# Building the count table of a graph network: rows of destinations picked by products with one-hots instead of indirect reads

## The chip, the cores and the metric

The kernel runs on one core of one Trainium2 chip. The metric is the device time of one execution in microseconds. Three runs of the kernel before took 2031.22, 2030.61 and 2039.32 us; the median is 2031.22 us.

## The reference, cut to what matters

A graph of 3125 nodes with 96 features and 53125 edges, sorted by destination, goes through four layers (two normalised hops, two edge convolutions with a maximum, sixteen hops with teleport, two graph convolutions). Every hop is a sum over edges:

```python
src = jnp.concatenate([_s, _d, _loop]); dst = jnp.concatenate([_d, _s, _loop])
_o = jnp.argsort(dst, stable=True); src = src[_o]; dst = dst[_o]
...
def hop(h):
    return jax.ops.segment_sum(norm[:, None] * h[src], dst, num_segments=N)
```

The kernel does a hop as a matrix product with a table of counts: how often each source stands at each destination. That table is the same for all hops and is built once, at the start, from `src` and `dst`.

## The kernel before, in words

`build_counts` (from L205) builds the table; a barrier of all engines stands behind it, and everything else follows. The edges lie in 125 partition rows of 425 (`di`, `si`). Node destinations are grouped in 625 windows of 5; the edges of a window are one run of the sorted list, read as up to 125 consecutive edge values. The work ahead of the table goes by these steps:

- ACT and SP load `dst` and `src` (L307, L308, L397, L398) and ACT the last destination of each partition row (`pv`, L401), which the segment mask needs.
- DVE makes the identities and a triangle (L528 to L531), then `below` (L539): for each of 640 window starts, is it above the first destination of partition row p? PE sums this over p (L444), and DVE gets from it, for each window, the partition row `at_row` in which its first edge lies (L542 to L545).
- POOL reads those rows of `dst` from DRAM, 128 at a time, with five indirect DMAs (L359). ACT counts with a sum of signs how many values of such a row lie below the window's start (L408), and DVE turns that into the first edge `begin` (L554).
- Meanwhile DVE works out three values of each edge, `ev` (L546 to L550); ACT stores them to DRAM (L421). SP has stored padding behind them (L316).
- POOL reads the 625 windows of edge values with five more indirect DMAs (L364). PE turns window group 0 (L458 to L463), ACT copies the keys (L414, L415), and DVE makes the one-hots of 25 tiles (L593), which PE multiplies into the table (L483).

Each engine runs its own list in the order in which the code stands, with semaphores between them. Three orders matter: POOL issues all five row reads ahead of the first window read; DVE's first one-hot waits for the keys and for `asked`, which POOL gives after its fifth window read (`v.wait_ge(s_asked, 1)`); SP stores the 625 window starts one value at a time (L323) once all `begin` are there.

Of the kernel before, what the change touches and what calls it, by code (L numbers as in the profile page):

```python
# [15 lines left out]
F16 = mybir.dt.float16  # L16
BF16 = mybir.dt.bfloat16
I32 = mybir.dt.int32
ALU = mybir.AluOpType
# [4 lines left out]
P = 125  # L24
# [180 lines left out]
def build_counts(c, src, dst, xs, x):  # L205
# [3 lines left out]
    with ExitStack() as st:  # L209
# [5 lines left out]
        def spare(k, cols, dt, rows=P, skip=0):  # L215
# [16 lines left out]
        pv, pvf, first = sb("pv", [P, 1], I32), sb("pvf", [P, 1]), sb("first", [P, 1])  # L232
        at_row, at_row_i = sb("at_row", [Q, GN]), sb("at_row_i", [Q, GN], I32)
        lo_dst, sign_sum, begin = sb("lo_dst", [Q, GN]), sb("sign_sum", [Q, GN]), sb("begin", [Q, GN], I32)
# [11 lines left out]
        rows = table[:, 11:11 + GN, SPARE:SPARE + 3 * WIN].rearrange("p g (e a) -> p g e a", a=3)  # L246
        dst_row = [spare(16 + g, C, I32, Q) for g in range(GN)]
        signs = [spare(16 + g, C, F16, Q, 2 * C) for g in range(GN)]
# [22 lines left out]
            sem(f"b_{n}") for n in ("pv", "zero", "ids", "lane", "ident", "below", "count", "at_row", "signs", "begin", "ch", "pad"))  # L271
        s_row, s_win = ([sem(f"b_{n}{g}") for g in range(GN)] for n in ("row", "win"))
        (s_turned, s_keys, s_hot, s_pe, s_flush, s_digit, s_by_f, s_idx, s_idx_out, s_ceil, s_clear) = (
# [30 lines left out]
        with nc.Block() as block:  # L304
            @block.sync
            def _(sp):
                sp.dma_start(di[0:WHOLE, :], dst_v[0:WHOLE, :]).then_inc(s_dst, 16)  # L307
                sp.dma_start(si[WHOLE:P, :], src_v[WHOLE:P, :]).then_inc(s_src, 16)  # L308
                sp.wait_ge(s_zero, 1)
                for i in range(GT):  # L310
                    n = min(CH, E // ET - i * CH)
                    sp.dma_start(by_tile[0:n, i, :], src[i * CH * ET:(i * CH + n) * ET].rearrange("(t p) -> t p", p=ET)).then_inc(s_cols, 16)
                sp.dma_start(by_tile[E // ET % CH:E // ET % CH + 1, GT - 1, 0:E % ET],
                             src[E // ET * ET:E].rearrange("(o p) -> o p", o=1)).then_inc(s_cols, 16)
                sp.wait_ge(s_pad, 1)
                sp.dma_start(ev_flat[3 * E:3 * E + P * PADS].rearrange("(p c) -> p c", p=P), pad).then_inc(s_padded, 16)  # L316
                sp.wait_ge(s_src16, 1)
                sp.dma_start(c["src_d"][:, 0:E].rearrange("o (p c) -> (o p) c", p=P), src16).then_inc(s_stored, 16)
                sp.wait_ge(s_mask, 1)
                sp.dma_start(c["mask_d"][:, 0:E].rearrange("o (p c) -> (o p) c", p=P), mask).then_inc(s_stored, 16)  # L320
                sp.wait_ge(s_begin, GN)
                with nc.allow_non_contiguous_dma(reason="the starts of the windows, single values"):
                    sp.dma_start(c["start_d"].rearrange("o (g q) -> (o q) g", q=Q), begin[:, :]).then_inc(s_put, 16)  # L323
                sp.wait_ge(s_put, 16)
                sp.dma_start(start[:, 0:NW], c["start_d"][:, 0:NW]).then_inc(s_got, 16)
                sp.dma_start(xs[:, :, :], node_view(x)).then_inc(s_x, 16)
                sp.wait_ge(s_ceil, 6)

                def on_window(r, t, j, n, m):
                    sp.wait_ge(s_added, m + 1)  # L330
                    sp.sem_inc(s_gate, 1)
                    begins = sp.value_load(start[0:1, bass.ds(n, 1)], min_val=0, max_val=E)
                    sp.dma_start(win[:, :], c["ev_d"][bass.ds(begins + (r * WIN + WIN), WIN), :]).then_inc(s_load, 16)
                rounds_and_windows(sp, on_window)
                sp.wait_ge(s_stored, 32)
                sp.wait_ge(s_x, 16)

            @block.gpsimd
            def _(pool):
# [3 lines left out]
                          allow_small_or_imprecise_dtypes=True).then_inc(s_lane, 1)  # L343
                pool.memset(pv[:, :], -1).then_inc(s_pv, 1)
                pool.iota(edge_dst, pattern=[[W, GN * Q]], base=0, channel_multiplier=0,
                          allow_small_or_imprecise_dtypes=True).then_inc(s_ids, 1)
# [10 lines left out]

                def row(g):
                    pool.indirect_dma_start(out=dst_row[g], out_offset=None, in_=dst_v,  # L359
                                            in_offset=bass.IndirectOffsetOnAxis(ap=at_row_i[:, g:g + 1], axis=0)).then_inc(s_row[g], 16)  # L360

                def window(g):
# [3 lines left out]

                pool.wait_ge(s_at_row, 1)
                for g in range(GN):
                    row(g)
                pool.wait_ge(s_edges, 32)  # L370
# [25 lines left out]
            def _(act):  # L396
                act.dma_start(di[WHOLE:P, :], dst_v[WHOLE:P, :]).then_inc(s_dst, 16)  # L397
                act.dma_start(si[0:WHOLE, :], src_v[0:WHOLE, :]).then_inc(s_src, 16)  # L398
                act.wait_ge(s_pv, 1)
                with nc.allow_non_contiguous_dma(reason="the last dst of each partition, single values"):  # L400
                    act.dma_start(pv[1:P, 0:1], dst_v[0:P - 1, C - 1:C]).then_inc(s_prev, 16)  # L401
# [3 lines left out]
                def signs_of(g):  # L405

                    act.wait_ge(s_row[g], 16)
                    act.activation(signs[g], dst_row[g], ACT.Sign, scale=-1.0, bias=lo_dst[:, g:g + 1],  # L408
                                   accum_out=sign_sum[:, g:g + 1]).then_inc(s_signs, 1)

                def keys_of(g):
# [3 lines left out]
                    act.copy(within[:, gs], ps_key[0:WIN, 2 * Q:3 * Q]).then_inc(s_keys, 1)  # L415

                act.wait_ge(s_src, 32)
                act.copy(srcf, si).then_inc(s_srcf, 1)
                act.wait_ge(s_ev, 1)
                for ps in (slice(0, WHOLE), slice(WHOLE, P)):  # L420
                    act.dma_start(ev_flat[0:3 * E].rearrange("(p c) -> p c", p=P)[ps, :],  # L421
                                  ev[ps, :, :].rearrange("p c a -> p (c a)")).then_inc(s_edges, 16)
                act.wait_ge(s_less, 1)
# [17 lines left out]
            def _(pe):  # L441
                pe.wait_ge(s_below, 1)
                for g in range(GN):
                    last = pe.matmul(ps_misc[0:Q, g:g + 1], below[:, g * Q:(g + 1) * Q], ones[:, 0:1], start=True, stop=True)  # L444
                last.then_inc(s_count, 1)
                pe.wait_ge(s_ident, 1)
                pe.wait_ge(s_by_f, 1)
# [26 lines left out]

                turn(0)
                for t in range(T):
                    pe.wait_ge(s_hot, t + 1)
# [36 lines left out]
            def _(v):  # L514
                ch = Chain(v, s_ch)

                def tile_of(out, a, size):

                    ch(v.tensor_scalar(out, a, float(size // 2), 1.0 / size, ALU.subtract, ALU.mult))
                    ch(v.tensor_scalar(out, out, MAGIC, MAGIC, ALU.add, ALU.subtract))  # L520

                v.memset(ones[:, :], 1.0)
                v.memset(minus[:, 0, :], -float(T))
                v.memset(minus[:, 1, :], -1.0)
                v.memset(start[:, NW:NW + 1], E)
                v.memset(at[:, :, N:ATW], 0.0)
                v.wait_ge(s_lane, 2)
                ch(v.tensor_scalar(ident[:, :], lane[:, :], row_no[:, :], None, ALU.is_equal))  # L528
# [3 lines left out]
                v.wait_ge(s_tri, 1)  # L532
                v.wait_ge(s_ids, 3)
                v.tensor_scalar(lo_dst[:, :], lo_dst[:, :], 0.5, None, ALU.subtract).then_inc(s_less, 1)
                v.sem_inc(s_ident, 1)

                v.wait_ge(s_dst, 32)
                ch(v.tensor_copy(first[:, :], di[:, 0:1]))
                v.tensor_scalar(below, edge_dst, first[:, :], None, ALU.is_gt).then_inc(s_below, 1)  # L539
                ch(v.tensor_copy(dstf, di))  # L540
                v.wait_ge(s_count, 1)
                ch(v.tensor_scalar(at_row[:, :], ps_misc[0:Q, 0:GN], 1.0, 0.0, ALU.subtract, ALU.max))  # L542
                v.tensor_copy(at_row_i[:, :], at_row[:, :]).then_inc(s_at_row, 1)
                v.wait_ge(s_at_row, 1)
                ch(v.tensor_scalar(at_row[:, :], at_row[:, :], float(C), C / 2.0, ALU.mult, ALU.add))  # L545
                v.tensor_scalar(ev[:, :, 2], dstf, float(SRC_MID), None, ALU.subtract)  # L546
                v.wait_ge(s_srcf, 1)
                tile_of(tmp, srcf, P)
                v.tensor_copy(ev[:, :, 1], tmp)
                v.scalar_tensor_tensor(ev[:, :, 0], tmp, -float(P), srcf, ALU.mult, ALU.add).then_inc(s_ev, 1)  # L550

# [7 lines left out]
                v.tensor_scalar(src16, srcf, float(SRC_MID), None, ALU.subtract).then_inc(s_src16, 1)  # L559
                begin_of(1)  # L560
                v.wait_ge(s_prev, 16)
                ch(v.tensor_copy(pvf[:, :], pv[:, :]))
# [1356 lines left out]
```

## Time and profile before

| | |
|---|---|
| median of three runs | 2031.22 us (2030.61 to 2039.32) |
| profiled execution, from first to last instruction | 2239.9 us |
| first one-hot of the table starts on DVE | 20.55 us |
| last one-hot starts on DVE | 110.17 us |
| busy share of PE / DVE / ACT / POOL | 90% / 56% / 30% / 34% |

The page gives the profiled execution as its span of 2239.9 us alone; no time around it is shown. It is 208.7 us longer than the median of the runs, so differences are read in it and carried over to the median. Times in rows are from the start of the span. A row of the timeline has the start, the duration, the engine, the line, the operation and what it reads and writes; the bracket is the engine's idle time before it and what ended that. Names: `counts` stands for everything that lies in the unused end of the table (`di`, `si`, `ev`, `below` and others), `misc_ps`, `key_ps` and `count_ps` are banks of PE's results, `edge_values` is the edge values in DRAM.

### The profile page before, as it was taken

The page shows a single profiled execution, that of the slowest core. Times are in us where ns is not written, and L with a number is a line of the kernel's source. Part 1 is how long each engine was busy: PE and PEld are TensorE (multiplying, and loading weights), DVE is VectorE, ACT ScalarE, POOL GpSimd, SP SyncE. Part 2 cuts the span into 40 slices and gives each one's busy share as a digit, 9 for nine tenths or more (in the row PEclk, how much of TensorE's full clock was granted, in tenths as well). Part 3 has the DMA queues.
Part 4 walks back from the last instruction along what each step waited for, and adds up shares of the span by engine and source line. Part 5 has one row for each costly group of instructions (what it writes and reads, how often), then busy time and mean ns, then how long its engine had stood idle before and what let it go on. Part 6 is the DMA issues. An engine that isn't in the chain of part 4 may idle for free. (4 is left out here: it accounts for less than half of the span.)

```text
span 2239.9 us, 56134 instructions
## 1 busy us (share of the span) xinstructions
PE 2018.3 (90%) x23489; PEld 1907.0 (85%) x23489; DVE 1244.8 (56%) x3485; ACT 673.7 (30%) x1939; POOL 761.8 (34%) x762
## 2 busy tenths in 40 slices
PE   4599689899998679989898799999999999999998
PEld 3589588788887568877787799999999999999988
DVE  8946466666665356666666644444444444444645
ACT  6834222222222112222222333333333333333434
POOL 2558366666666366666666300000000000000000
PEclk9999899999999789999999899999999999999999
DMA  3068445555555445555555300000000000000000
GB/s 77 1 192 223 117 120 143 141 137 142 139 144 133 107 108 138 140 133 144 139 140 135 97 2 2 2 2 2 2 2 2 2 2 2 2 2 2 2 2 23
DMA packets 157812, 170.30 MB, mean 76 GB/s; under 512 B 40369, under 2 KB 146284, under 8 KB 157557
## 3 DMA queue, kind: packets, MB, share of 16 engines
q1 hardware_dynamic: 105165, 90.68, 15.4%
q0 software_dynamic: 20464, 32.18, 7.6%
q10 hardware_dynamic: 31928, 43.84, 5.5%
q8 instruction: 184, 3.01, 0.6%
q14 instruction: 71, 0.58, 0.1%
HBM read 100.90 MB, written 65.69 MB: 74 GB/s over the span
## 5 line engine op out<-in xcount | busy, mean ns | idle before, releaser
L1469 PE MATMUL c_taken<-rows,conv_hot 125*128 125x192 f16 x6500 | 645.3, 252 | 97.5 <-issue 90.1
L1420 POOL DMA_INDIRECT conv_rows<-messages,idx_all x572 | 580.8, 1015 | 364.2 <-issue 129.8
L1469 PEld LDWEIGHTS c_taken<-rows,conv_hot 125*128 125x128 f16 x6500 | 546.5, 100 | 160.9 <-issue 150.1
L1720 PE MATMUL l_ps<-rows,counts 125*128 125x192 f16 x5625 | 466.2, 246 | 0.0
L1720 PEld LDWEIGHTS l_ps<-rows,counts 125*128 125x128 f16 x5625 | 464.1, 98 | 0.0
L1534 DVE TENSOR_SCALAR conv_hot<-head_offset_srcs 125x640 f16<-125x640 f16 x1300 | 348.4, 327 | 184.5 <-DMA c_mask<-segment_mask 69.3
L1720 PE MATMUL l_ps<-conv_rows,counts 125*128 125x192 f16 x5000 | 414.0, 246 | 0.8 <-DVE conv_rows L1865 0.8
L1720 PEld LDWEIGHTS l_ps<-conv_rows,counts 125*128 125x128 f16 x5000 | 412.6, 98 | 1.0 <-DVE conv_rows L1865 1.0
L1544 DVE TENSOR_TENSOR_SCAN c_scanned<-c_mask,c_scanned,c_msg 96x512 f32<-96x512 bf16 x208 | 265.1, 1274 | 173.2 <-remote 81.7
L1856 DVE SCALAR_TENSOR_TENSOR l_uf<-l_ps,l_cf,l_wide 125x96 f32<-125x96 f32 x400 | 127.3, 318 | 318.5 <-ACT l_wide L1791 318.5
L1597 ACT ACTIVATE c_back<-c_tr 128x384 f32<-128x384 f32 x208 | 101.9, 490 | 507.4 <-PE c_tr L1493 190.7
L1791 ACT ACTIVATE l_wide<-l_ps,l_cl 125x96 f32<-125x96 f32 x400 | 135.6, 339 | 295.0 <-PE l_ps L1720 285.8
L1493 PE MATMUL c_tr<-ident,c_scanned 96*128 96x96 f32 x832 | 108.4, 250 | 17.3 <-issue 8.7
L1458 PE MATMUL c_msg<-ident,conv_rows 128*96 128x128 f16 x728 | 112.6, 222 | 4.5 <-issue 4.4
L1457 PE MATMUL c_msg<-ident,conv_rows 128*96 128x128 f16 x728 | 112.4, 222 | 1.8 <-issue 1.6
L1862 DVE TENSOR_TENSOR l_uf<-l_uf,l_wide 125x96 f32<-125x96 f32 x400 | 103.3, 258 | 13.6
L1458 PEld LDWEIGHTS c_msg<-ident,conv_rows 128*96 128x96 f16 x728 | 86.0, 125 | 25.4 <-issue 6.6
L1493 PEld LDWEIGHTS c_tr<-ident,c_scanned 96*128 96x128 f32 x832 | 83.2, 143 | 20.7 <-issue 11.3
L1795 ACT ACTIVATE conv_rows<-l_uf 125x96 f16<-125x96 f32 x200 | 56.6, 283 | 135.8 <-DVE l_uf L1862 135.8
L1457 PEld LDWEIGHTS c_msg<-ident,conv_rows 128*96 128x96 f16 x728 | 88.3, 126 | 3.5 <-issue 3.5
L1865 DVE SCALAR_TENSOR_TENSOR conv_rows<-conv_rows,l_uf 125x96 f16<-125x96 f16 x200 | 51.7, 258 | 70.0 <-ACT conv_rows L1795 70.0
L1589 ACT ACTIVATE conv_rows<-c_taken 128x384 f16<-128x384 f32 x104 | 42.7, 411 | 153.5 <-PE c_taken L1469 104.5
(297 smaller groups left out, 1772.6 us busy)
## 6 DMA issues: line engine op xcount, KB each, us to landing
running_max<-c_back ACTq DMA_DIRECT2D x208, 192.0 KB
c_attr<-attr_halves SPq DMA_DIRECT2D x206, 128.0 KB
c_mask<-segment_mask SPq DMA_DIRECT2D x206, 96.0 KB
conv_rows<-messages,idx_all POOLq DMA_INDIRECT x572
head_srcs<-sources SPq DMA_DIRECT2D x50, 160.0 KB
l0a_raw<-in_ea_t SPq DMA_DIRECT2D x50, 132.8 KB, 3.2
attr_halves<-l0a_hi SPq DMA_DIRECT2D x50, 132.8 KB, 3.3
attr_halves<-l0a_lo SPq DMA_DIRECT2D x50, 132.8 KB, 3.3
```

Source lines behind the costliest of these rows:

```text
L1420: pool.indirect_dma_start(out=gat[:, i % 2, j, :], out_offset=None, in_=c["y_d"], in_offset=bass.IndirectOffsetOnAxis(ap=idx_all[:, i * IT ...
L1457: pe.matmul(to, row[:, 0:F], ident16[:, :], start=False, stop=False)
L1458: last = pe.matmul(to, row[:, F:2 * F], ident16[:, :], start=False, stop=(j == GT - 1))
L1469: return pe.matmul(acc[:, (NB * i + j // 2) % ACCS, j % 2 * (2 * F):(j % 2 + 1) * (2 * F)], hot[:, slot + k, j * ET:(j + 1) * ET], y[:, t, :],
L1493: last = pe.transpose(tr[0:ET, g % 2, j * F:(j + 1) * F], scanned[0:F, g % 2, j * ET:(j + 1) * ET], ident[0:F, 0:F])
L1534: last = v.tensor_scalar(hot[:, SLOTS[h % len(SLOTS)] + k, :], off[:, :], float(t * P - SRC_MID), None, ALU.is_equal)
L1544: v.tensor_tensor_scan(scanned[0:F, k, :], mk[:, n % AHEAD, :], msg[0:F, k, :], scanned[0:F, 1 - k, GW - 1:GW], ALU.add, ALU.max).then_inc ...
L1597: act.activation(back[:, g % 2, :], tr[0:ET, g % 2, 0:GT * F], ACT.Copy, scale=1.0 / YS).then_inc(s_back, 1)
L1720: return pe.matmul(ps[:, bank, at_col:at_col + 2 * F], at[:, k, t * P:t * P + 128], u[hop % 2][:, k, :], start=(k == 0 and at_col == 0), s ...
L1791: act.activation(clo[:, b, :], result(hop, t, 1), ACT.Copy, scale=(cl if hop < count else cl_next)[:, t:t + 1]).then_inc(s_clo, 1)
L1856: v.scalar_tensor_tensor(uf[:, t, :], result(hop, t, 0), (cf if hop < count else cf_next)[:, t:t + 1], clo[:, b, :], ALU.mult, ALU.add).th ...
L1862: v.tensor_tensor(uf[:, t, :], uf[:, t, :], xa[:, t, :], ALU.add).then_inc(s_uf, 1)
```

## The change

The row reads from DRAM go. A second comparison gives DVE, for each window and partition row, whether the window's first edge lies in that row (`in_row`, a one-hot up to its sign); PE multiplies it with the destination column of `ev`, so that the picked rows appear in `count_ps`, and ACT takes the signs from there. For that comparison ACT loads one more column: the first destination of the next partition row (`after`). The destination column of `ev` is made by ACT, its tile column too; DVE's identities, triangle and float copy of `dst` come after the edge values instead of before; the store of the edge values moves from ACT's queue to SP's, ahead of the padding's.

```diff
@@ SP
+                sp.wait_ge(s_ev, 2)
+                for ps in (slice(0, WHOLE), slice(WHOLE, P)):
+                    sp.dma_start(ev_flat[0:3 * E]...[ps, :], ev[ps, :, :]...).then_inc(s_edges, 16)
                 sp.wait_ge(s_pad, 1)
@@ POOL
+                pool.memset(after[:, :], 2 * N).then_inc(s_pv, 1)
-                pool.wait_ge(s_at_row, 1)
-                for g in range(GN):
-                    row(g)
                 pool.wait_ge(s_edges, 32)
@@ ACT
-                act.wait_ge(s_pv, 1)
+                act.wait_ge(s_pv, 2)
+                    act.dma_start(after[0:P - 1, 0:1], dst_v[1:P, 0:1]).then_inc(s_after, 16)
                     act.dma_start(pv[1:P, 0:1], dst_v[0:P - 1, C - 1:C]).then_inc(s_prev, 16)
-                    act.wait_ge(s_row[g], 16)
-                    act.activation(signs[g], dst_row[g], ACT.Sign, scale=-1.0, bias=lo_dst[:, g:g + 1],
+                    act.wait_ge(s_rows, g + 1)
+                    act.activation(signs[g], ring[0:Q, g, 0:C], ACT.Sign, bias=lo_dst[:, g:g + 1],
+                act.wait_ge(s_mid, 1)
+                act.wait_ge(s_dst, 32)
+                act.activation(ev[:, :, 2], di, ACT.Identity, bias=mid[:, 0:1]).then_inc(s_ev2, 1)
                 act.wait_ge(s_src, 32)
                 act.copy(srcf, si).then_inc(s_srcf, 1)
-                act.wait_ge(s_ev, 1)
-                for ps in (slice(0, WHOLE), slice(WHOLE, P)):
-                    act.dma_start(ev_flat[0:3 * E]...[ps, :], ev[ps, :, :]...).then_inc(s_edges, 16)
+                act.wait_ge(s_tmp, 1)
+                act.copy(ev[:, :, 1], tmp).then_inc(s_ev, 1)
@@ PE
+                pe.wait_ge(s_in_row, 1)
+                pe.wait_ge(s_ev2, 1)
+                for g in range(GN):
+                    pe.matmul(ring[0:Q, g, 0:C], in_row[:, g * Q:(g + 1) * Q], ev[:, :, 2], start=True, stop=True).then_inc(s_rows, 1)
                 turn(0)
+                pe.wait_ge(s_signs, GN)
@@ DVE
+                v.wait_ge(s_after, 16)
+                v.tensor_copy(after_f[:, :], after[:, :])
...
                 v.tensor_scalar(below, edge_dst, first[:, :], None, ALU.is_gt).then_inc(s_below, 1)
+                v.wait_ge(s_below, 1)
+                v.scalar_tensor_tensor(in_row, edge_dst, after_f[:, :], below, ALU.is_gt, ALU.subtract).then_inc(s_in_row, 1)
+                v.wait_ge(s_srcf, 1)
+                tile_of(tmp, srcf, P)
+                v.sem_inc(s_tmp, 1)
+                v.scalar_tensor_tensor(ev[:, :, 0], tmp, -float(P), srcf, ALU.mult, ALU.add).then_inc(s_ev, 1)
...
```

DVE, from its first wait at the start of the program, before (`b_at_row_i` is the index of the row reads, `counts` in L539 is `below`):

```order
L528 TENSOR_SCALAR ident<-b_lane,b_row_no 128x128 [waits b_lane]
L529 CAST ident<-ident 128x128 [waits b_ch]
L530 TENSOR_SCALAR b_ident<-ident 128x128
L531 TENSOR_SCALAR b_tri<-b_lane,b_row_no 125x125
L534 TENSOR_SCALAR b_lo_dst<-b_lo_dst 128x5 [waits b_ids,b_tri]
L538 CAST b_first<-counts 125x1 [waits b_dst]
L539 TENSOR_SCALAR counts<-counts,b_first 125x640 [waits b_ch]
L540 CAST counts<-counts 125x425
L542 TENSOR_SCALAR b_at_row<-misc_ps 128x5 [waits b_count,b_ch]
L543 CAST b_at_row_i<-b_at_row 128x5 [waits b_ch]
```

The same place in the changed program (L541 is `below`, L543 `in_row`, L526 to L547 the edge values):

```order
L537 CAST b_after_f<-b_after 125x1 [waits b_after,b_ids]
L539 CAST b_first<-counts 125x1 [waits b_dst]
L540 MEMSET b_first 1x1 [waits b_ch]
L541 TENSOR_SCALAR counts<-counts,b_first 125x640 [waits b_ch]
L543 SCALAR_TENSOR_TENSOR counts<-counts,b_after_f 125x640 [waits b_below]
L526 TENSOR_SCALAR counts<-counts 125x425 [waits b_srcf]
L527 TENSOR_SCALAR counts<-counts 125x425 [waits b_ch]
L547 SCALAR_TENSOR_TENSOR counts<-counts 125x425 [waits b_ch]
L549 TENSOR_SCALAR b_lo_dst<-b_lo_dst 128x5 [waits b_ids]
L551 TENSOR_SCALAR b_at_row<-misc_ps 128x5 [waits b_count]
L552 TENSOR_SCALAR b_at_row<-b_at_row 128x5 [waits b_ch]
L554 TENSOR_SCALAR ident<-b_lane,b_row_no 128x128 [waits b_lane,b_ch]
```

The identities went behind the edge values, and DVE's first wait is now for the loaded column `after`. SP's queue, from the loads by tile on, before:

```order
L312 DMA counts<-in_src 103x128
L313 DMA counts<-in_src 1x5
L316 DMA edge_values<-counts 125x1281 [waits b_pad]
L318 DMA sources<-counts 125x425 [waits b_src16]
L320 DMA segment_mask<-counts 125x425 [waits b_mask]
L323 DMA window_starts<-b_begin 128x5x1 [waits b_begin]
```

And in the changed program:

```order
L314 DMA counts<-in_src 103x128
L315 DMA counts<-in_src 1x5
L319 DMA edge_values<-counts 112x1275 [waits b_ev]
L319 DMA edge_values<-counts 13x1275
L322 DMA edge_values<-counts 125x1281 [waits b_pad]
L324 DMA sources<-counts 125x425 [waits b_src16]
```

The two stores of the edge values, which stood on ACT's queue, now stand on SP's between the loads by tile and the padding; what follows keeps its order.

## Rows read from the trace of the kernel before

**Rows 1.** DVE in three stretches: columns are busy us and (x instructions) by engine.
```profile
0.00:20.55 20.55, 2.68 (x15) 1.77 (x15) 11.14 (x33) 6.39 (x15) 14.33 (x25) 1.00 0.60 143
20.55:111.95 91.40, 54.02 (x817) 48.11 (x817) 91.40 (x60) 76.05 (x158) 29.63 (x1) 0.94 0.09 16
```

**Rows 2.** Timeline of PE and DVE from the first window's landing on.
```profile
18.19 0.37 PE L458 MATMUL key_ps<-ident,counts 128*125 128x128 f16 x1 [3.85 <-DMA counts<-edge_values,b_begin]
...
20.55 1.83 DVE L593 TENSOR_TENSOR b_low<-b_lane,rows 125x3200 f16<-125x3200 f16 x1 [2.63 <-ACT counts L415]
```

**Rows 3.** Timeline of POOL: row reads (L359), then window reads (L364).
```profile
6.79 1.36 POOL L359 DMA_INDIRECT counts<-in_dst,b_at_row_i  x1 [2.18 <-DVE b_at_row_i L543]
8.45 1.43 POOL L359 DMA_INDIRECT counts<-in_dst,b_at_row_i  x1 [0.30 <-issue]
...
12.68 1.00 POOL L359 DMA_INDIRECT counts<-in_dst,b_at_row_i  x1 [0.30 <-issue]
13.98 0.95 POOL L364 DMA_INDIRECT counts<-edge_values,b_begin  x1 [0.30 <-issue]
15.23 0.94 POOL L364 DMA_INDIRECT counts<-edge_values,b_begin  x1 [0.30 <-issue]
...
18.98 0.95 POOL L364 DMA_INDIRECT counts<-edge_values,b_begin  x1 [0.30 <-issue]
```

**Rows 4.** Timeline of ACT and SP's queue: loads, stores, first signs.
```profile
1.79 0.34 ACTq L401 DMA_DIRECT2D b_pv<-in_dst  x1
4.05 0.55 ACT L418 CAST counts<-counts 125x425 f32<-125x425 int32 x1 [0.40 <-DMA counts<-in_src]
9.19 0.86 ACTq L421 DMA_DIRECT2D edge_values<-counts  x2
11.95 0.65 ACT L408 ACTIVATE counts<-counts,b_lo_dst 128x425 f16<-128x425 int32 x1 [7.35 <-DMA counts<-in_dst,b_at_row_i]
...
17.45 0.41 SPq L323 DMA_DIRECT2D window_starts<-b_begin  x1
```

**Rows 5.** Timeline of DVE ahead of the one-hots.
```profile
1.92 2.58 DVE L529 CAST ident<-ident 128x128 f16<-128x128 f32 x1
4.49 0.27 DVE L531 TENSOR_SCALAR b_tri<-b_lane,b_row_no 125x125 f32<-125x125 f16 x1
4.92 0.15 DVE L538 CAST b_first<-counts 125x1 f32<-125x1 int32 x1
5.11 0.55 DVE L539 TENSOR_SCALAR counts<-counts,b_first 125x640 f16<-125x640 f32 x1
7.10 0.37 DVE L519 TENSOR_SCALAR counts<-counts 125x425 f32<-125x425 f32 x1
8.32 0.84 DVE L550 SCALAR_TENSOR_TENSOR counts<-counts 125x425 f16<-125x425 f32 x1
12.72 0.21 DVE L554 TENSOR_SCALAR b_begin<-b_sign_sum,b_at_row 128x1 int32<-128x1 f32 x1 [3.56 <-issue]
15.37 0.39 DVE L565 TENSOR_SCALAR counts<-counts 125x425 bf16<-125x425 f32 x1
```

**Rows 6.** DMA queues: packets, MB, share; 4.0:4.4, 12.4:13.0, 15.0:18.0, 18.0:19.6 in order.
```profile
q10 hardware_dynamic: 60, 0.00, 8.4%
...
q10 hardware_dynamic: 11, 0.01, 5.9%
...
q0 software_dynamic: 125, 0.29, 32.7%
...
q0 software_dynamic: 74, 0.17, 131.3%
```

**Rows 7.** DMA issues: KB each, median us from issue to landing.
```profile
window_starts<-b_begin SPq DMA_DIRECT2D x1, 2.5 KB, 9.8
counts<-edge_values,b_begin POOLq DMA_INDIRECT x5, 9.5
```

More of the change, by code:

```diff
@@ L232, in build_counts @@
         pv, pvf, first = sb("pv", [P, 1], I32), sb("pvf", [P, 1]), sb("first", [P, 1])
-        at_row, at_row_i = sb("at_row", [Q, GN]), sb("at_row_i", [Q, GN], I32)
+        after, after_f, mid = sb("after", [P, 1], I32), sb("after_f", [P, 1]), sb("mid", [P, 1])
+        at_row = sb("at_row", [Q, GN])
         lo_dst, sign_sum, begin = sb("lo_dst", [Q, GN]), sb("sign_sum", [Q, GN]), sb("begin", [Q, GN], I32)
@@ L246, in build_counts @@
         rows = table[:, 11:11 + GN, SPARE:SPARE + 3 * WIN].rearrange("p g (e a) -> p g e a", a=3)
-        dst_row = [spare(16 + g, C, I32, Q) for g in range(GN)]
+        in_row = spare(16, GN * Q, F16)
         signs = [spare(16 + g, C, F16, Q, 2 * C) for g in range(GN)]
@@ L271, in build_counts @@
             sem(f"b_{n}") for n in ("pv", "zero", "ids", "lane", "ident", "below", "count", "at_row", "signs", "begin", "ch", "pad"))
-        s_row, s_win = ([sem(f"b_{n}{g}") for g in range(GN)] for n in ("row", "win"))
+        s_win = [sem(f"b_win{g}") for g in range(GN)]
+        s_after, s_mid, s_ev2, s_tmp, s_rows, s_in_row = (sem(f"b_{n}") for n in ("after", "mid", "ev2", "tmp", "rows", "in_row"))
         (s_turned, s_keys, s_hot, s_pe, s_flush, s_digit, s_by_f, s_idx, s_idx_out, s_ceil, s_clear) = (
@@ L314, in _ @@
                              src[E // ET * ET:E].rearrange("(o p) -> o p", o=1)).then_inc(s_cols, 16)
+                sp.wait_ge(s_ev, 2)
+                for ps in (slice(0, WHOLE), slice(WHOLE, P)):
+                    sp.dma_start(ev_flat[0:3 * E].rearrange("(p c) -> p c", p=P)[ps, :],
+                                 ev[ps, :, :].rearrange("p c a -> p (c a)")).then_inc(s_edges, 16)
                 sp.wait_ge(s_pad, 1)
@@ L356, in _ @@
                 pool.memset(tile_f[:, T - 1:T], 1.0).then_inc(s_clear, 1)
-                def row(g):
-                    pool.indirect_dma_start(out=dst_row[g], out_offset=None, in_=dst_v,
-                                            in_offset=bass.IndirectOffsetOnAxis(ap=at_row_i[:, g:g + 1], axis=0)).then_inc(s_row[g], 16)
                 def window(g):
@@ L398, in _ @@
                 act.dma_start(si[0:WHOLE, :], src_v[0:WHOLE, :]).then_inc(s_src, 16)
-                act.wait_ge(s_pv, 1)
-                with nc.allow_non_contiguous_dma(reason="the last dst of each partition, single values"):
+                act.wait_ge(s_pv, 2)
+                with nc.allow_non_contiguous_dma(reason="the last dst of each partition and the first of the next, single values"):
+                    act.dma_start(after[0:P - 1, 0:1], dst_v[1:P, 0:1]).then_inc(s_after, 16)
                     act.dma_start(pv[1:P, 0:1], dst_v[0:P - 1, C - 1:C]).then_inc(s_prev, 16)
@@ L415, in keys_of @@
                     act.copy(within[:, gs], ps_key[0:WIN, 2 * Q:3 * Q]).then_inc(s_keys, 1)
+                act.wait_ge(s_mid, 1)
+                act.wait_ge(s_dst, 32)
+                act.activation(ev[:, :, 2], di, ACT.Identity, bias=mid[:, 0:1]).then_inc(s_ev2, 1)
                 act.wait_ge(s_src, 32)
                 act.copy(srcf, si).then_inc(s_srcf, 1)
-                act.wait_ge(s_ev, 1)
-                for ps in (slice(0, WHOLE), slice(WHOLE, P)):
-                    act.dma_start(ev_flat[0:3 * E].rearrange("(p c) -> p c", p=P)[ps, :],
-                                  ev[ps, :, :].rearrange("p c a -> p (c a)")).then_inc(s_edges, 16)
+                act.wait_ge(s_tmp, 1)
+                act.copy(ev[:, :, 1], tmp).then_inc(s_ev, 1)
                 act.wait_ge(s_less, 1)
@@ L520, in tile_of @@
                     ch(v.tensor_scalar(out, out, MAGIC, MAGIC, ALU.add, ALU.subtract))
+                v.memset(mid[:, :], -float(SRC_MID)).then_inc(s_mid, 1)
                 v.memset(ones[:, :], 1.0)
@@ L526, in _ @@
                 v.memset(at[:, :, N:ATW], 0.0)
+                v.wait_ge(s_ids, 1)
+                v.wait_ge(s_after, 16)
+                v.tensor_copy(after_f[:, :], after[:, :])
+                v.wait_ge(s_dst, 32)
+                ch(v.tensor_copy(first[:, :], di[:, 0:1]))
+                ch(v.memset(first[0:1, :], -1.0))
+                v.tensor_scalar(below, edge_dst, first[:, :], None, ALU.is_gt).then_inc(s_below, 1)
+                v.wait_ge(s_below, 1)
[4 more added lines that the diff above has]
+                v.scalar_tensor_tensor(ev[:, :, 0], tmp, -float(P), srcf, ALU.mult, ALU.add).then_inc(s_ev, 1)
+                v.wait_ge(s_ids, 3)
+                v.tensor_scalar(lo_dst[:, :], lo_dst[:, :], SRC_MID + 0.5, None, ALU.subtract).then_inc(s_less, 1)
+                v.wait_ge(s_count, 1)
+                ch(v.tensor_scalar(at_row[:, :], ps_misc[0:Q, 0:GN], 1.0, 0.0, ALU.subtract, ALU.max))
+                ch(v.tensor_scalar(at_row[:, :], at_row[:, :], float(C), C / 2.0, ALU.mult, ALU.add))
                 v.wait_ge(s_lane, 2)
@@ L532, in _ @@
                 v.wait_ge(s_tri, 1)
-                v.wait_ge(s_ids, 3)
-                v.tensor_scalar(lo_dst[:, :], lo_dst[:, :], 0.5, None, ALU.subtract).then_inc(s_less, 1)
                 v.sem_inc(s_ident, 1)
[L537 to L550, printed above, removed]
+                v.tensor_copy(dstf, di).then_inc(s_at_row, 1)
                 def begin_of(g):
@@ L560, in _ @@
                 begin_of(1)
+                v.wait_ge(s_at_row, 1)
                 v.wait_ge(s_prev, 16)
```

## The prediction

> **What bounds the kernel now.** I read the page first: the profiled execution spans 2239.9 us, and the change touches only the building of the count table, so I went to the first 120 us. The busy times by stretch come next [rows 1]: from 20.55 to 111.95 us DVE is busy 91.40 of 91.40 us. It makes one-hots without a gap, and whatever PE, ACT or a DMA does in that stretch hides behind it; what follows stands behind a barrier and moves with its end. So the change is worth what it moves the first one-hot, at 20.55 us, and nothing else. Backwards from there, in the timelines: DVE waited 2.63 us for the keys that ACT copies, and PE had waited for the first window read, which was there at 18.19 [rows 2]. POOL issued that read at 13.98, straight behind the fifth row read of 12.68 [rows 3]; the 0.30 us ahead of it is POOL's own dispatch. The row reads began at 6.79 and fed ACT's first sign only at 11.95, after 7.35 us of idleness [rows 4]. The chain before is thus: `below` (5.11) [rows 5], row index, five row reads on POOL, window read, keys, one-hots. The stores of the edge values, issued at 9.19 [rows 4], are nearly as late: ACT's queue still moves 11 packets between 12.4 and 13.0 [rows 6] and none from 13.0 to 13.2. So when the row reads go, the edge values' store is late next.
>
> **The change part by part.** I call the issue of the first window read W; it is 13.98 before. After the change it needs `begin` of group 0 and the stored edge values.
>
> The new load. DVE's first wait is now for `after`, 124 single values in the place on ACT's queue where `pv` stood (issue at 1.79 [rows 4]). With `pv` there, that queue moves 60 packets between 4.0 and 4.4 [rows 6] and none from 4.4 to 4.7, so I take 4.5 for the landing; no earlier than 4.1, since the sources ahead of it on that queue released ACT at 4.05 [rows 4], no later than 4.9. Before, DVE had the identities in that time (L529 alone spans 2.58 us from 1.92) and came to `first` at 4.92 [rows 5]. Moving the identities away therefore gains little by itself: the wait for `after` stands where they stood, and `pv`, now behind it, is not needed before the mask.
>
> DVE to the edge values. Three small instructions of about 0.2 us each with their waits (4.92 to 5.11 is one such step [rows 5]) make 0.5, so `below` starts at 5.0 and ends 0.55 later [rows 5], at 5.6 with its wait. `in_row` is not in the trace: at least 0.55, as L539 of the same 640 columns, at most 0.84 x 640 / 425 = 1.26, as L550 with its two tensors [rows 5]; I take 0.9, which is nearer the middle, since L550 ran beside a row read of POOL: 6.5. The tile steps are two of L519's 0.37 and two waits, 0.8: 7.3. The last value is L550's 0.84: 8.15; ACT's copy of the tile column, 0.55 as L418 [rows 4], runs beside it. Before, the edge values were ready at 8.32 + 0.84 = 9.16 [rows 5]. The cast of the tile column, the destination column and the conversion of `dst` left this stretch of DVE, `in_row` entered it: 1.0 us earlier in all.
>
> The store. SP issues it at 8.2; its queue has nothing waiting ahead, the padding and the stores of sources and mask now wait behind it, and only the fifth window read needs the padding, 5 us after W. Before, the store took from 9.19 to about 13.0, 3.8 us, with five row reads on the same DMA engines. These go. A floor is the 2.6 us that `pv` took from 1.79 to 4.4; I take 3.2, between the two: landed at 11.4, and with POOL's 0.30 [rows 3] W = 11.7. The ends together give W from 10.4 to 13.0.
>
> `begin` of group 0. The five products replace 5.2 us (6.79 to 11.95 [rows 3, 4]) by something unseen in the trace. A product of 128 columns spans 0.37 us [rows 2], so one of 425 columns takes at most 1.2, and the first ends by 7.8. ACT starts signs behind its tile copy and DVE's `lo_dst`, at 8.4; about 0.85 later group 0 has its sum. DVE meanwhile has the row arithmetic and the identities: four instructions of 0.27 each, as L531 [rows 5], and a cast, so `begin` follows at about 10.2, 1.2 us ahead of the stored values. That is the cover of the whole row picking, of the signs and of the moved identities: they cost nothing as long as they stay within it.
>
> From W to the first one-hot. Before, 20.55 - 13.98 = 6.57 us: 4.2 until the window is there (18.19 [rows 2]), 2.4 for turning and keys. DVE also waits for `asked`, after five window reads: 18.98 + 0.95 - 13.98 = 5.95 [rows 3], which does not shrink if the window lands sooner. So 6.0 is the least; I take the measured 6.57. The other four windows have slack: group 1 is turned after PE's second tile, some 9 us later. PE's new wait for all signs is over at about 12.
>
> The sum: first one-hot at 11.7 + 6.57 = 18.3 instead of 20.55, 2.3 us less. The profiled execution goes from 2239.9 to 2237.6 us; it is 208.7 us longer than the median of the runs, but this stretch is a chain of latencies, so I carry the 2.3 us over whole: 2031.2 - 2.3 = 2028.9 us.
>
> **The rivals.** First, slower: the starts' store catches the first window. SP writes 640 single values once all `begin` are there; it was issued at 17.45, 3.5 us after W [rows 3, 4], and took 9.8 us [rows 7]. While it is going on, window reads crawl: between 15.0 and 18.0 POOL's queue moved 125 packets in 32.7% of 16 engines' 3 us, 0.13 us each; between 18.0 and 19.6 its 74 packets took 131.3% of 1.6 us, 0.45 each [rows 6]; reads issued from 15.23 on took 9.5 us at the median of those with a landing [rows 7], against 4.2 for the first. After the change the last `begin` comes at about 13.2 (10.2 and some 3 us of the same DVE instructions that stood from 12.72 to 17.45, without their waits for rows), so the starts go out 1.5 us behind W instead of 3.5. If the first window's packets are still under way, it lands after 9.5 us: 11.7 + 9.5 + 2.4 = 23.6, 3.0 us later than before, 2034.2 us. It loses against before from a delay of 2.3 us on. Against it: the row reads' packets no longer stand ahead of the window's. Chance 0.20. The Trainium skill (DMA: Bandwidth & Descriptors, Specifications) says that transfers below 512 B are done as read-modify-write; the 9.8 us for 2.5 KB agrees with a dear small write.
>
> Second, the identities stall again. L529 spanned 2.58 us while POOL filled memory [rows 5]; if that repeats, `begin` of group 0 comes at 12.8, W at 13.1, the first one-hot at 19.7: 0.9 us gained, 2030.3 us. POOL's fills are over by then; 0.10.
>
> Third, POOL's issues are slowed by DVE. The first two row reads took 1.36 and 1.43 instead of 0.95 [rows 3], beside DVE's float instructions of 7.10 to 9.16 [rows 5]. If that hits the first two window reads, `asked` comes at W + 5.95 + 0.41 + 0.48 = W + 6.84, which replaces 6.57: 2.0 us gained, 2029.2 us. Against it: the read of 15.23 took 0.94 [rows 3] though DVE's L565 stands in it [rows 5]. Chance 0.10. The Trainium skill (SBUF — State Buffer, Who interferes with whom) has it that DVE in a two-port mode and GpSimd exclude each other on a shared pair of ports, so that one fully blocks; the 2.58 us of L529 agrees, the 0.94 us does not.
>
> Fourth, all ends are good: W at 10.4 and 6.0 from there, the first one-hot at 16.4, 4.2 us gained, 2027.0 us. 0.15. That the change doesn't do what it says has no room: the row reads are gone from POOL's list.
>
> **How the numbers follow.** The forecast has 0.45, the rivals 0.20, 0.10, 0.10 and 0.15. The likeliest case is 2028.9, its own range 2027.5 to 2030.5. The range for all is 2026 to 2035: the cases reach from 2027.0 to 2034.2, and the runs shown of before lie up to 8.7 us apart. A measurement of this kernel can tell about 0.5%, 10 us, from no change; every case lies within it, since the whole stretch ahead of the first one-hot is 20.55 us and no rival moves it by more than 4.2. So 0.94 for no change, 0.03 for faster and 0.03 for slower, for something that no row shows.
>
> **What would show it.** In the profile after: the first one-hot near 18.3; `below` near 5.0, straight behind the landing of `after`; the stores on SP's queue near 8.2; the first window read near 11.7 with POOL waiting for the store and not for `begin`; DVE without gaps for 91.4 us from there. It is wrong if the first one-hot waits for a window that takes over 5 us, if `begin` is the last to come, or if DVE pauses among the one-hots because PE waits for a later window.

## The result and the profile after

The changed kernel is slower: 2039.28 us (median of 20 runs) against 2031.18 us (20 runs) of the kernel before; the ratio is 1.0033 with a 95% interval of 1.0022 to 1.0044, that is 6.7 us (4.5 to 8.9) of 2031.18; the two medians lie 8.1 us apart. The forecast was 2028.9 us and the range ended at 2035.

The timeline of the changed kernel, picked rows of ACT's, SP's, POOL's, PE's and DVE's lists in order of time (they answer to [rows 2 to 5]):

```profile
5.05 0.15 DVE L537 CAST b_after_f<-b_after 125x1 f32<-125x1 int32 x1 [3.75 <-DMA b_after<-in_dst]
6.00 0.89 DVE L543 SCALAR_TENSOR_TENSOR counts<-counts,b_after_f 125x640 f16<-125x640 f32 x1
8.66 0.77 SPq L319 DMA_DIRECT2D edge_values<-counts  x2
10.25 0.21 DVE L564 TENSOR_SCALAR b_begin<-b_sign_sum,b_at_row 128x1 int32<-128x1 f32 x1
11.58 1.32 POOL L367 DMA_INDIRECT counts<-edge_values,b_begin  x1 [6.97 <-DMA edge_values<-counts]
12.78 0.41 SPq L329 DMA_DIRECT2D window_starts<-b_begin  x1
...
25.73 0.37 PE L464 MATMUL key_ps<-ident,counts 128*125 128x128 f16 x1 [13.87 <-DMA counts<-edge_values,b_begin]
28.09 1.83 DVE L604 TENSOR_TENSOR b_low<-b_lane,rows 125x3200 f16<-125x3200 f16 x1 [14.85 <-ACT counts L416]
```

The reader sees the chain of the forecast up to 11.58, and then a hole: the first window read, issued 2.4 us earlier than before, has its data only at 25.73, 14.1 us later instead of 4.2. The first one-hot starts at 28.09 instead of 20.55, 7.5 us late. SP's store of the 640 window starts (the 625 and the fill of the last group), issued at 12.78, lands 13.1 us later, at 25.88, close to the read:

```profile
window_starts<-b_begin SPq DMA_DIRECT2D x1, 2.5 KB, 13.1
```

Behind the first one-hot the stretch of DVE is as before, as the busy times show (columns as in [rows 1]):

```profile
28.09:119.48 91.39, 55.39 (x817) 49.51 (x817) 91.39 (x60) 76.14 (x158) 29.64 (x1) 0.93 0.05 14
```

DVE is again busy without a gap, so the 7.5 us move the end of the stretch whole; they lie within the interval of the measured difference.

The spans, 2239.9 and 2038.1 us, must not be compared: the profiled execution of before was longer than any of its runs. The page's group of the convolution's products shows where, first before, then after:

```profile
L1469 PE MATMUL c_taken<-rows,conv_hot 125*128 125x192 f16 x6500 | 645.3, 252 | 97.5 <-issue 90.1
```
```profile
L1480 PE MATMUL c_taken<-rows,conv_hot 125*128 125x192 f16 x6500 | 572.2, 246 | 0.9 <-DVE conv_hot L1545 0.9
```

From the first to the last of these products it is 985.8 us before and 781.1 after. Nearly all of the excess thus lay in the edge convolutions, far behind the table.

### The profile page after: what moved, and what is told of

The parts are those of the page before. It is cut to its first block and busy times, and to the rows that moved or that the text cites. A ratio compares the mean times of both kernels' runs of the same rounds, so it can differ in the third digit from the quotient of the medians.

```text
span 2038.1 us, 56149 instructions
## 1 busy us (share of the span) xinstructions
PE 1933.1 (95%) x23494; PEld 1889.5 (93%) x23494; DVE 1270.2 (62%) x3486; ACT 676.5 (33%) x1941; POOL 729.2 (36%) x758
## 5 line engine op out<-in xcount | busy, mean ns | idle before, releaser
L1431 POOL DMA_INDIRECT conv_rows<-messages,idx_all x572 | 553.3, 967 | 206.7 <-issue 139.5
L1480 PE MATMUL c_taken<-rows,conv_hot 125*128 125x192 f16 x6500 | 572.2, 246 | 0.9 <-DVE conv_hot L1545 0.9
L1480 PEld LDWEIGHTS c_taken<-rows,conv_hot 125*128 125x128 f16 x6500 | 536.4, 98 | 1.6 <-DVE conv_hot L1545 1.3
L1545 DVE TENSOR_SCALAR conv_hot<-head_offset_srcs 125x640 f16<-125x640 f16 x1300 | 379.1, 347 | 84.8 <-PE c_taken L1480 71.2
L1468 PE MATMUL c_msg<-ident,conv_rows 128*96 128x128 f16 x728 | 108.9, 218 | 1.3 <-DMA conv_rows<-messages,idx_all 1.2
L1469 PE MATMUL c_msg<-ident,conv_rows 128*96 128x128 f16 x728 | 108.9, 219 | 0.0
L1504 PE MATMUL c_tr<-ident,c_scanned 96*128 96x96 f32 x832 | 103.8, 246 | 4.4 <-DVE c_scanned L1555 4.4
L1469 PEld LDWEIGHTS c_msg<-ident,conv_rows 128*96 128x96 f16 x728 | 83.8, 122 | 19.5
L1806 ACT ACTIVATE rows<-l_uf 125x96 f16<-125x96 f32 x175 | 49.5, 283 | 118.5 <-DVE l_uf L1873 118.5
L1468 PEld LDWEIGHTS c_msg<-ident,conv_rows 128*96 128x96 f16 x728 | 86.1, 123 | 2.2 <-DMA conv_rows<-messages,idx_all 2.2
```

The costliest lines, as they stand in the source:

```text
L1431: pool.indirect_dma_start(out=gat[:, i % 2, j, :], out_offset=None, in_=c["y_d"], in_offset=bass.IndirectOffsetOnAxis(ap=idx_all[:, i * IT ...
L1468: pe.matmul(to, row[:, 0:F], ident16[:, :], start=False, stop=False)
L1469: last = pe.matmul(to, row[:, F:2 * F], ident16[:, :], start=False, stop=(j == GT - 1))
L1480: return pe.matmul(acc[:, (NB * i + j // 2) % ACCS, j % 2 * (2 * F):(j % 2 + 1) * (2 * F)], hot[:, slot + k, j * ET:(j + 1) * ET], y[:, t, :],
L1504: last = pe.transpose(tr[0:ET, g % 2, j * F:(j + 1) * F], scanned[0:F, g % 2, j * ET:(j + 1) * ET], ident[0:F, 0:F])
L1545: last = v.tensor_scalar(hot[:, SLOTS[h % len(SLOTS)] + k, :], off[:, :], float(t * P - SRC_MID), None, ALU.is_equal)
```

## The experiments

**Theory 1**: SP's store of the 640 window starts, one value each, now goes out 1.2 us behind the first window read instead of 3.5, and while these writes are under way, reads crawl. **Theory 2**: the window read waits for the stores of padding, sources and mask. **Theory 3**: rows read just after they were written are slow.

**1. Starts stored last.** In the changed kernel:

```diff
                 sp.wait_ge(s_begin, GN)
+                for g in range(GN):
+                    sp.wait_ge(s_win[g], 16)
```

> The changed kernel, but SP stores the window starts only when all five window reads have landed. Theory 1 (the 640 single values on their way to DRAM hold up the first window's read, which took 14.1 us instead of 4.2): the first window lands within 5 us of its issue, the first one-hot starts at 17.5 to 18.5 us (28.09 in the changed kernel, 20.55 before), the time is 2028 to 2030 us, ratio to before 0.9985 to 0.9992. Theory 2 (the window read waits for the stores of padding, sources and mask, which now share the DMA engines with it): the first one-hot stays at 26 to 28.5 us and the ratio at 1.003. Theory 3 (rows of edge values read right after they were written are slow): as theory 2.

The timeline of this run:

```profile
11.46 1.28 POOL L369 DMA_INDIRECT counts<-edge_values,b_begin  x1 [6.85 <-DMA edge_values<-counts]
17.23 0.37 PE L466 MATMUL key_ps<-ident,counts 128*125 128x128 f16 x1 [5.53 <-DMA counts<-edge_values,b_begin]
19.34 0.41 SPq L331 DMA_DIRECT2D window_starts<-b_begin  x1
19.59 1.82 DVE L606 TENSOR_TENSOR b_low<-b_lane,rows 125x3200 f16<-125x3200 f16 x1 [6.51 <-ACT counts L418]
```

The window lands in 5.8 us and the first one-hot moves from 28.09 to 19.59. The ratio is 0.9993 (0.9979 to 1.0008): the slowdown is gone. Theories 2 and 3 can't be the cause of these 8.5 us. But 5.8 is more than the 5 us that theory 1 allowed, and 19.59 is 1.1 us behind its latest one-hot. POOL's queue between 15.8 and 17.4, first in the changed kernel, then here (packets, MB, share of 16 engines):

```profile
q0 software_dynamic: 41, 0.09, 64.1%
```
```profile
q0 software_dynamic: 92, 0.22, 50.2%
```

64.1% of 16 engines' 1.6 us over 41 packets is 0.40 us each; without the starts it is 0.14.

**2. Padding stored first**, ahead of SP's wait for the edge values, the starts as in the changed kernel:

```diff
+                sp.wait_ge(s_pad, 1)
+                sp.dma_start(ev_flat[3 * E:3 * E + P * PADS].rearrange("(p c) -> p c", p=P), pad).then_inc(s_padded, 16)
                 sp.wait_ge(s_ev, 2)
...
-                sp.wait_ge(s_pad, 1)
-                sp.dma_start(ev_flat[3 * E:3 * E + P * PADS].rearrange("(p c) -> p c", p=P), pad).then_inc(s_padded, 16)
                 sp.wait_ge(s_src16, 1)
```

> The changed kernel, but SP stores the padding ahead of its wait for the edge values, as the kernel before did. Theory 1: the first window still lands over 10 us after its issue, the first one-hot starts at 26 to 30 us, ratio to before about 1.003. Theory 2: the window lands within 6 us, first one-hot near 19 us, ratio below 1.000. Theory 3: as theory 1.

The starts were issued at 11.85, the first window landed 10.5 us after its issue at 12.63, the first one-hot started at 25.50, and the ratio is 1.0029 (1.0012 to 1.0046). Theory 2 falls as the main cause. The one-hot came half a microsecond ahead of what was expected; the stores of the edge values, behind the padding, landed 4.6 us after their issue instead of 2.6, so that the read went out 1 us later.

**3. The kernel before, starts stored last** (the edit of the first experiment).

> The kernel before, but SP stores the window starts only when all five window reads have landed. Theory 1: the first window of before was already there when the starts went out, so the first one-hot stays within 0.5 us of 20.55 us; the reads of the fourth and fifth window, which took 9.7 and 9.2 us, land in about 5; the time is unchanged within 1.5 us. Theories 2 and 3: nothing changes, the later window reads included.

First one-hot at 19.99 us, the reads' median landing 3.1 us, ratio 0.9990 (0.9973 to 1.0008). Without the starts the first window lands in 3.6 us instead of 4.2, and the one-hot comes 0.56 us sooner, just past the 0.5 that were allowed: before, the first window was nearly clear of the starts.

**4. The kernel before with a second store of single values**, of a tile of 640 values to a DRAM tensor of its own:

```diff
+                sp.wait_ge(s_begin, 2)
+                    sp.dma_start(c["decoy_d"].rearrange("o (g q) -> (o q) g", q=Q), lo_dst[:, :]).then_inc(s_decoy, 16)
                 sp.wait_ge(s_mask, 1)
```

> The kernel before with a second store of 640 single values to a DRAM tensor of its own, issued by SP behind the second begin, about 0.7 us after the first window read; its result is not used. Theory 1: the first window read takes 8 to 15 us instead of 4.2, the first one-hot starts at 24 to 31 us, the time is 4 to 10 us longer (ratio 1.002 to 1.005). Theories 2 and 3: the first one-hot within 0.5 us of 20.55 us, ratio 1.000.

Issues between 13.5 and 15 us, with KB and us to landing:

```profile
counts<-edge_values,b_begin POOLq DMA_INDIRECT x1, 12.1
second_starts<-b_lo_dst SPq DMA_DIRECT2D x1, 2.5 KB, 10.8
```

SP issues the second store at 14.24, 0.3 us behind the first window read. The first one-hot starts at 28.47, ratio 1.0049 (1.0032 to 1.0067). The one store reproduces the loss in a kernel that has nothing of the change. With the first experiment this shows theory 1.

A first window that meets such a store is there about when the store has landed (issue and time to landing added): at 25.73 against 25.88 in the changed kernel, 23.14 against 22.85 in the second experiment, 26.11 against 25.04 here. So the landing goes with the end of the store, and the price with the store's own duration.

**5 to 8. What the remaining 1.1 us of the first experiment are, and what in the store hurts.** The fifth cuts the padding's store in 112 and 13 rows, the seventh puts the stores of sources and mask behind the starts, the eighth does both, all with the starts last. The fifth and the seventh against the changed kernel, without the wait lines of the first experiment and POOL's wait for both parts of the padding:

```diff
-                sp.dma_start(ev_flat[3 * E:3 * E + P * PADS].rearrange("(p c) -> p c", p=P), pad).then_inc(s_padded, 16)
+                for ps in (slice(0, WHOLE), slice(WHOLE, P)):
+                    sp.dma_start(ev_flat[3 * E:3 * E + P * PADS].rearrange("(p c) -> p c", p=P)[ps, :], pad[ps, :]).then_inc(s_padded, 16)
```
```diff
+                    sp.dma_start(c["start_d"].rearrange("o (g q) -> (o q) g", q=Q), begin[:, :]).then_inc(s_put, 16)
                 sp.wait_ge(s_src16, 1)
...
                 sp.dma_start(c["mask_d"][:, 0:E].rearrange("o (p c) -> (o p) c", p=P), mask).then_inc(s_stored, 16)
-                sp.wait_ge(s_begin, GN)
-                with nc.allow_non_contiguous_dma(reason="the starts of the windows, single values"):
-                    sp.dma_start(c["start_d"].rearrange("o (g q) -> (o q) g", q=Q), begin[:, :]).then_inc(s_put, 16)
```

The sixth asks what in the starts' store hurts. Against the fourth:

```diff
-                    sp.dma_start(c["decoy_d"].rearrange("o (g q) -> (o q) g", q=Q), lo_dst[:, :]).then_inc(s_decoy, 16)
+                    sp.dma_start(c["decoy_d"].rearrange("o (q g) -> (o q) g", q=Q), lo_dst[:, :]).then_inc(s_decoy, 16)
```

That makes 128 runs of 20 bytes of it.

> The kernel of the first experiment (starts stored last) with the padding's store cut in 112 and 13 partition rows, as the stores of the edge values are. Of the first experiment's one-hot at 19.59 us, some 1.5 us are open: its first window took 5.8 us where that of before with the starts last took 3.6. Theory 2a (the padding's packets, on few DMA engines, delay the window's): the window lands in 4 to 4.5 us, first one-hot at 18.0 to 18.6 us. Theory 2b (sources' and mask's stores delay it): no change, 19.4 to 19.8. Theory 2c (POOL's first indirect DMA of a program costs more, whichever it is): no change, 19.4 to 19.8.

> The kernel of the first experiment with the stores of sources and mask behind that of the starts. Theory 2b: the window lands in 4 to 4.5 us, first one-hot at 18.0 to 18.6 us. Theories 2a and 2c: 19.4 to 19.8 us.

> The changed kernel with the starts stored last, the padding's store split and the sources and mask behind. If theories 2a and 2b each hold in part: window in 3.6 to 4.2 us, first one-hot at 17.5 to 18.2 us, ratio to before 0.9982 to 0.9995. If 2c alone holds: first one-hot at 19.2 to 19.8 us, ratio 0.999 to 1.000.

> As the fourth experiment (before with a second store of 2560 bytes behind the second begin), but the 640 values lie in DRAM as 128 runs of 20 bytes, not as 640 single values. Theory 1a (it is the number of small writes that counts): the first window takes under 7 us (12.2 in the fourth), first one-hot at 20.3 to 23 us. Theory 1b (any store of below 512 bytes to DRAM does it, or bytes to one place): as the fourth, one-hot at 27 to 29 us.

First one-hots of the fifth, the seventh and the eighth:

```profile
17.26 1.83 DVE L607 TENSOR_TENSOR b_low<-b_lane,rows 125x3200 f16<-125x3200 f16 x1 [4.95 <-ACT counts L419]
```
```profile
17.07 1.83 DVE L606 TENSOR_TENSOR b_low<-b_lane,rows 125x3200 f16<-125x3200 f16 x1 [4.02 <-ACT counts L418]
```
```profile
16.56 1.87 DVE L607 TENSOR_TENSOR b_low<-b_lane,rows 125x3200 f16<-125x3200 f16 x1 [3.70 <-ACT counts L419]
16.58 0.94 POOL L370 DMA_INDIRECT counts<-edge_values,b_begin  x1 [0.30 <-issue]
...
31.87 1.83 DVE L607 TENSOR_TENSOR b_low<-b_lane,rows 125x3200 f16<-125x3200 f16 x1 [1.39 <-PE count_ps L493]
```

The first one-hots come 2.3 and 2.5 us ahead of the first experiment's 19.59 with one measure each, more than expected; the window lands in 4.1, 3.4 and 2.9 us instead of 5.8. In the fifth 0.6 us of the gain are not the padding's: there DVE's wait for `after` ended at 4.12 instead of 4.88, ahead of any store of SP's that was moved, and the read went out sooner by 0.6. In the landing alone theories 2a and 2b still both hold, with 1.7 and 2.4 us, and 2c falls. The stores of padding, sources and mask thus delay the read, by up to 2.9 us together. The fifth and the seventh ran once each. The eighth starts its one-hots 4.0 us ahead of before; its time is 2030.10 against 2030.76 us, ratio 0.9993 (0.9978 to 1.0009), so a gain can't be told from none. It also loses 1.4 us again at 31.87, where DVE waits for PE, and the seventh 0.4 us at 31.32; the tenth, with the same stores but the starts earlier, has no such gap. In the eighth ACT had stood 2.19 us just before, for something that the profile doesn't name; the cause stays open.

The sixth, issues between 14 and 15.2 us:

```profile
counts<-edge_values,b_begin POOLq DMA_INDIRECT x1, 5.0
second_starts<-b_lo_dst SPq DMA_DIRECT2D x1, 2.5 KB, 4.7
```

The same 2560 bytes in 20-byte runs took 4.7 us instead of 10.8 and held the window at 5.0 instead of 12.1; again the read lands with the store, at 19.42 against 19.22. First one-hot 21.79, ratio 1.0003 (0.9987 to 1.0020). Theory 1a holds as far as the bytes go: they are the same, so the price is not theirs. That it is the number of writes is not shown by itself, as their length and which values lie side by side changed with it.

**9. The kernel before with the stores of the seventh experiment**, and **10. the eighth with the starts behind the first window alone**:

```diff
-                for g in range(GN):
-                    sp.wait_ge(s_win[g], 16)
+                sp.wait_ge(s_win[0], 16)
```

> The kernel before with the starts stored when all windows have landed and the stores of sources and mask behind that; its row reads stay. It gives what the change itself is worth once no store disturbs the first window. Theory: POOL is held by the row reads until 13.7 us whatever the stores do, so the first window read is issued at 13.9 to 14.1 us, lands in about 3 us, and the first one-hot starts at 19.2 to 20.0 us, 2.6 to 3.4 us behind the 16.56 us of the eighth experiment. Rival (the row picking by products is worth nothing in itself, the gain of the eighth experiment is the stores'): first one-hot at 16.5 to 18 us. Time within 0.1% of before.

> The kernel of the eighth experiment, but SP stores the starts as soon as the first window read alone has landed. Theory 1, with slack for the later windows: the first one-hot stays at 16.3 to 17.0 us, the later windows take 8 to 14 us each, and DVE still has no gap among the one-hots, so the end of the last one-hot is 91.4 us behind the start of the first. If the later windows have no slack: gaps of 1 us or more among DVE's first ten one-hots.

First one-hots of the ninth, and of the tenth with its last:

```profile
13.91 0.94 POOL L366 DMA_INDIRECT counts<-edge_values,b_begin  x1 [0.30 <-issue]
...
19.07 1.84 DVE L595 TENSOR_TENSOR b_low<-b_lane,rows 125x3200 f16<-125x3200 f16 x1 [1.69 <-ACT counts L417]
```
```profile
16.48 1.82 DVE L606 TENSOR_TENSOR b_low<-b_lane,rows 125x3200 f16<-125x3200 f16 x1 [3.65 <-ACT counts L418]
16.54 2.58 POOL L369 DMA_INDIRECT counts<-edge_values,b_begin  x1 [0.30 <-issue]
...
106.10 1.78 DVE L606 TENSOR_TENSOR b_hot<-b_lane,rows 125x3150 f16<-125x3150 f16 x1
```

With SP's stores out of the way the row reads still hold POOL to 13.91, and the first one-hot comes at 19.07 (a little ahead of the expected 19.2), 2.0 us behind the seventh and 2.5 behind the eighth; its time gives a ratio of 0.9993 (0.9971 to 1.0015) to before. That is the change by itself: with the padding's store ahead, as in the ninth, the window takes 2.8 us, as in the eighth (2.9), so the 2.5 are the cleaner difference. In the tenth the starts leave at 14.15; the second read, issued at 12.78, still lands in 2.5 us, which was not expected, the third and the fifth take 11.3 and 10.8, and DVE has no gap: from 16.48 to 106.10 is 89.6 us, as in [rows 1, 2] from 20.55 to 110.17. The later windows have slack. Its single run took 2027.88 us; one run does not tell a gain from before, whose runs beside it took 2030.05 to 2042.80.

## Why the prediction was wrong

- *What bounds the kernel*: held. DVE is gapless behind the first one-hot, in the changed kernel for 91.39 us, and the time followed the first one-hot: 7.5 us late in the profile, 6.7 measured (4.5 to 8.9).
- *The new load, DVE to the edge values, the store*: held within 0.6 us a step. `after` let DVE start at 5.05 (4.5 forecast), `in_row` took 0.89 (0.9), the stores were issued at 8.66 (8.2) and landed sooner (2.6 us, the floor, not 3.2), so W was 11.58 (11.7). POOL waited for the store, not for `begin`. That W is so near is in part luck: `after` came later than the latest time given, 4.9, and the late issue (0.5 us) and the shorter store (0.6) cancel. In the seven profiles that have `after`, DVE's wait for it ends anywhere from 4.12 to 5.05.
- *`begin` of group 0*: 10.25 (10.2). No stall of the identities: L555 took 0.23 us. The second rival did not come.
- *From W to the first one-hot*: this step failed. The prediction took "the measured 6.57"; it was 16.51, as the landing took 14.1 us and not 4.2. The duration was copied from a place where the starts went out 3.5 us behind the read to one where they went out 1.2 us behind it.
- *The first rival* named this mechanism and its place, gave it 0.20 and priced it at 23.6 us; it was 28.09. Its landing of 9.5 us came from the fourth and fifth read of before, issued at 17.73 and 18.98, when the store of 17.45 had begun; these too landed a little behind its end, 27.25. Counted to the end of the store, the rival's own figures give 13.2 + 9.8 = 23.0 for the window and, with its 2.4, 25.4 for the one-hot; the rest is the store itself, which took 13.1 us instead of 9.8. With that the bound of 4.2 us for any rival, and the end of the range at 2035, were too narrow. The reason against it, that the row reads' packets no longer stand ahead, was worth less than the head start that went: POOL's queue moves no packet from 11.6 to 13.9, so the read was only starting when the starts came at 12.78. With the last `begin` at its own estimate of 13.2, 1.5 us behind W and well inside the 4.2 us of the landing, 0.20 was too low.
- *The third rival*, POOL's issues slowed by DVE: the first window read spans 1.32 us instead of 0.95, the second 0.95. The floor that it used, `asked` at W + 5.95, is not one: in the eighth experiment DVE starts at 16.56, 0.02 us before POOL's fifth read begins to span. By the Trainium skill (SBUF — State Buffer, Who interferes with whom) a DVE instruction with two inputs in SBUF, as the one-hots are, contends with GpSimd's reads only; the fifth read took 0.94 us beside a one-hot in the eighth and 2.58 in the tenth, which no run here explains.
- *The sum*: the change alone is worth 2.0 to 2.5 us at the first one-hot (ninth against seventh and eighth, one profile of each), the forecast 2.3; no run shows it in the time. What was missing was the price of the store that the change brought nearer.

## What to carry to other kernels

When a chain is shortened, list what else is released sooner by it, and look for the transfer whose place behind the chain was its only protection. A duration taken from the trace holds for its neighbours in time; when the neighbours move, price it with them. A store of single values to DRAM belongs behind the reads that matter, or in fewer, longer runs.

## What the runs showed of the hardware

A store of 640 single 4-byte values to DRAM takes 8.7 to 14.8 us. A first window read that meets it takes 10.5 to 14.1 us, instead of 2.8 to 5.8 where the starts wait for it, and is there about when the store has landed. As 128 runs of 20 bytes the store takes 4.7 us and leaves the read at 5.0. With the padding's store cut from 125 partition rows into 112 and 13, the read behind it lands in 4.1 us instead of 5.8 (one profile of each).
